# A new table of planned begins in a cross-attention and expert-FFN kernel on eight cores

## The chip, the cores and the metric

The kernel runs on the eight cores of one Trainium2 chip. Each core works alone on one sequence of the batch of eight; nothing is exchanged between cores. The metric is the device time of the slowest core in microseconds, as the median of several executions.

## The reference

```
x   = x + xattn(layernorm(x), ctx, ctx)        # x, ctx: (8, 1024, 512), float32
x   = x + ffn(layernorm(x))

xattn: q = Q@Wq+bq, k = C@Wk+bk, v = C@Wv+bv   # 16 heads of 32
       scores = q.k / sqrt(32), only |i-j| <= 128 is kept
       out = softmax(scores) @ v @ Wo + bo
ffn:   sel = sigmoid(x @ expert_sel.T)         # 16 experts, the 4 best are kept
       gates = chosen sel / their sum * route_scale
       out = sum over the chosen of gate * (relu(x @ keys[e]) @ values[e])
```

## The kernel before

Per core there is a sequence of 1024 tokens in 8 tiles of 128, in two blocks of 512. Every float32 product that needs accuracy is made of three products of split numbers: each operand is a high part (rounded by ScalarE, ACT) and a low part (the difference, made by VectorE, DVE, or GpSimd, POOL), and hi*hi, lo*hi and hi*lo are summed in one PSUM bank.

The stages are: tokens and context are loaded, the tokens are normed (ln_stats and ln_apply on DVE, ln_rstd on POOL), both are transposed on TensorE (PE; jobs "tx" and "tc") and projected to q, k and v (jobs "k", "q", "v", each in PARTS = 3 parts, begin and job). For each of 128 units (head and token tile) there are scores (score_rows or score on PE), the window mask with the row maximum (mask on DVE, L872), exp (ACT, L753), the reciprocal of the row sums (invert, DVE, L881, for two units), norm (POOL, L687), the transposition (turn, PE, L1106) and its evacuation (move, L525 on ACT or L527 on DVE, as MOVED_BY_ACT says), then pv on PE. Then come the output projection (out), residual and bias (res_bias on POOL, L694), the second layer norm (ln3_stats, ln3_rstd, ln3_apply at L912, turn2), the router (logits, sigmoid, choose, weigh at L950), and for each block 16 experts with hidden (PE, L1183), act_hi (ACT, L799), act_lo (DVE, L956), value (PE, L1208) and add (DVE, L968). All experts are computed; the gates of the ones that were not chosen are zero. The experts of the first block run beside the attention of the second.

The order of work is fixed ahead of time. streams() gives, for each kind of step, its steps in their fixed order. TIMES gives for each of them a planned begin in hundredths of a microsecond. all_steps() sorts all steps by that number into one list, items. The program of each engine then walks through items and issues only its own steps, each with the semaphore waits that it needs. The planned times are used for nothing else: an engine does not wait for them. What a different table changes is thus only in which order the kinds alternate on an engine (and in which order transfers are issued on SP's queue, and those that ACT issues on its own). An engine executes in order, so that a step that waits holds back all that stand behind it.

Places that matter below:

- SP (L578 to L651) issues load_rest (L589 to L591: bias_v and bias_o spread over 128 partitions, 256 KB each, and route_scale), load_sel (L587), load_weight (L548, after waits for the low parts of an earlier weight), load_tokens (L557: tokens 512 to 1023 in two transfers; first a wait until both halves of Wv have their low part), and store (L609 and L611: k or q to a scratch in HBM, after a wait for its evacuation).
- evac(v, t) (L855) waits at t = 0 for the three transfers of load_rest, and adds bias_v.
- weight_lo is made by DVE (L818) for the numbers in SPLIT_BY_DVE, and otherwise by POOL (L673): the first halves of Wq and Wv are POOL's. Part v(0) on PE waits for both halves of Wv.
- ln_stats(4) and later wait for the token loads (L833).
- The banks of PSUM for the jobs rotate: part v(3) can begin when evac(v, 1) has emptied its bank. hidden uses one bank: hidden(n+1, 0) waits until act_lo(n) has read it.
- store_out (L534) sends a finished tile of the output out; for the first block and every second tile of the second, ACT issues it (step final).

```
    for kind, steps in streams().items():
        timed += list(zip(TIMES.get(kind, (0,) * len(steps)), steps, strict=True))
    return [step for _, step in sorted(timed, key=lambda entry: entry[0])]
```

Of the kernel before, what the change touches and what calls it, by code (L numbers as in the profile page):

```python
# [67 lines left out]
        "job": (475, 590, 864, 1011, 1158, 1201, 1348, 1421, 1567, 1714, 1860, 2007, 2043, 2080, 2116, 2154, 2197,  # L68
# [5 lines left out]
        "round": (552, 667, 1332, 1425, 2066, 2124, 2182, 2240, 2298, 2346, 2394, 2442, 2490, 2555, 2615, 2758,  # L74
        3143, 3425, 3708, 4058, 4534, 5479, 7546, 8271, 8513, 8760, 9003, 9241, 9767, 10626, 12749, 13519),
        "evac": (616, 731, 1407, 1489, 2139, 2206, 2272, 2338, 2404, 2464, 2524, 2584, 2644, 2703, 2763, 2823,
        3216, 3498, 3781, 4131, 4833, 5552, 5662, 5988, 6227, 6791, 7052, 7677, 8356, 8587, 8824, 9069, 9305, 9852,
        10699, 11168, 11647, 12170, 12837, 13604),
# [9 lines left out]
        "ln_stats": (1549, 1650, 1796, 1897, 5872, 6548, 6851, 7489),
        "ln_rstd": (1664, 1765, 1911, 2012, 6055, 7116, 7170, 7604),
        "ln_apply": (1751, 1998, 2044, 2089, 7007, 7362, 7751, 7796),  # L90
        "sel": (2641,),
        "sel_split": (3282,),
        "score": (3883, 4137, 4454, 4899, 5198, 6470, 7168, 7725, 8064, 8326, 8770, 9263, 9822, 10409, 10743,
# [5 lines left out]
        "mask": (3958, 3992, 4026, 4060, 4229, 4287, 4334, 4382, 4557, 4604, 4652, 4699, 4991, 5038, 5086, 5133,  # L99
# [8 lines left out]
        "exp": (4009, 4116, 4166, 4215, 4293, 4353, 4414, 4474, 4621, 4682, 4742, 4802, 5238, 5298, 5359, 5419,  # L108
# [1125 lines left out]
```

## Time and profile before

| what | value |
|---|---|
| runs | 387.19 us median of 3 (386.85 to 387.31) |
| profiled execution, core 2 (slowest), first to last instruction | 385.0 us |
| spans of the eight cores in it | 382.6 to 385.0 us |
| PE busy | 375.6 us, 98% of the span |
| DVE busy | 286.1 us, 74% |
| ACT busy | 192.6 us, 50% |
| POOL busy | 180.1 us, 47% |
| moved by DMA | 42.71 MB, 111 GB/s in the mean |

The profile is of one execution and of its slowest core; times are counted from its first instruction. The runs' times contain what lies around the span too: 387.19 - 385.0 = 2.2 us. Busy shares are means over stages of different kinds: start-up with loads and DVE work, a long stretch of attention in which all engines take part, and expert products at the end.

### The profile page before, as it was taken

To read this page: it belongs to the slowest core of one execution; us is meant where nothing else is said; L and a number is where in the kernel's file an instruction comes from. 1 tells how busy PE (TensorE), PEld (TensorE's weight loads), DVE (VectorE), ACT (ScalarE), POOL (GpSimd) and SP (SyncE) were. 2 spreads that over 40 slices of the span, in tenths; PEclk is the share of its full clock that TensorE was granted. 3 is DMA by queue.
4 is the path that set the end of the run, shared out by engine and by line. 5 is a ranking of instruction groups with operands and counts; after the bars stand their busy time and mean duration, and the time that the engine had idled before them with its cause. 6 is when DMAs were issued, how large, how long until landed. Compare 5 with 4: busy or idle time off the path is not lost.

```text
span 385.0 us, 7118 instructions; the slowest of 8 cores (382.6 to 385.0 us)
## 1 busy us (share of the span) xinstructions
PE 375.6 (98%) x2266; PEld 299.3 (78%) x2266; DVE 286.1 (74%) x734; ACT 192.6 (50%) x482; POOL 180.1 (47%) x228
## 2 busy tenths in 40 slices
PE   7979999999999999999999999999999999999996
PEld 6967778776868787767888787788877888888884
DVE  3593786898869989979889677359777965765566
ACT  3272692589796895765566375212232332332220
POOL 2112273255534677765465555535633445445350
PEclk9998999999999999999999999999999999999999
DMA  7754628000487579158141215411332252545302
GB/s 194 214 169 143 113 74 247 1 3 3 165 174 185 150 206 216 39 94 207 50 93 47 78 60 163 121 46 41 97 65 74 83 154 67 132 139 136 85 0 111
DMA packets 38037, 42.71 MB, mean 111 GB/s; under 512 B 3424, under 2 KB 22880, under 8 KB 38000
## 3 DMA queue, kind: packets, MB, share of 16 engines
q1 hardware_dynamic: 37136, 40.68, 40.1%
q10 hardware_dynamic: 864, 1.57, 1.1%
q8 instruction: 19, 0.31, 0.4%
q14 instruction: 18, 0.15, 0.1%
HBM read 34.90 MB, written 6.82 MB: 108 GB/s over the span
## 4 chain that ended last, share of the span: by engine, by line
PE 85%; DVE 5%; DMA 3%; issue 2%; ACT 2%; SPq 1%; DVEq 0%; POOL 0%; ACTq 0%
PE bank L1183 22%; PE bank L1208 21%; PE bank L1106 10%; PE bank L1049 8%; PE bank L1145 6%; PE bank L1058 6%; PE bank L1126 5%; PE bank L1071 3%; PE bank L1090 3%; DMA x_in<-x_dram 3%; ACT probs L753 1%; PE bank L1163 1%; PE bank L1155 1%; DVE kq L846 1%; DVE ln_st L833 1%
## 5 line engine op out<-in xcount | busy, mean ns | idle before, releaser
L687 POOL TENSOR_SCALAR probs<-probs,row_inv 128x384 f32<-128x384 f32 (+1 forms) x128 | 72.4, 581 | 77.5 <-DVE row_inv L881 77.5
L968 DVE SCALAR_TENSOR_TENSOR x<-bank,gates,x 128x512 f32<-128x512 f32 x128 | 89.9, 743 | 15.1 <-PE bank L1208 14.4
L753 ACT ACTIVATE probs<-neg_scores,neg_max 128x384 f32<-128x384 f32 (+1 forms) x128 | 74.8, 589 | 12.0 <-DVE neg_max L872 10.9
L872 DVE CUSTOM_DVE_ANT_0 neg_scores<-bank,window 128x384 f32<-128x384 f32 (+1 forms) x128 | 62.8, 516 | 9.4 <-PE bank L1071 4.3
L705 POOL TENSOR_TENSOR values_lo<-raw_expert,values_hi 128x512 fp32r<-128x512 f32 x32 | 41.5, 1297 | 58.9 <-ACT values_hi L791 58.9
L1106 PE MATMUL bank<-ident,probs 128*128 128x128 f32 x352 | 51.8, 277 | 0.4 <-ACT probs_t L525 0.4
L799 ACT ACTIVATE active_hi<-bank 128x512 fp32r<-128x512 f32 x32 | 19.2, 599 | 65.3 <-PE bank L1183 49.0
L705 POOL TENSOR_TENSOR keys_lo<-raw_expert,keys_hi 128x512 fp32r<-128x512 f32 x32 | 41.4, 1294 | 21.1 <-ACT keys_hi L791 21.1
L1208 PE MATMUL bank<-values_hi,active_hi 128*128 128x512 f32 x128 | 50.8, 397 | 0.4 <-DVE x L968 0.4
L1183 PE MATMUL bank<-x_t_hi,keys_hi 128*128 128x512 f32 x128 | 51.1, 399 | 0.0
L1183 PE MATMUL bank<-x_t_hi,keys_lo 128*128 128x512 f32 x128 | 50.0, 390 | 0.0
L1208 PE MATMUL bank<-values_hi,active_lo 128*128 128x512 f32 x128 | 50.0, 390 | 0.0
L1208 PE MATMUL bank<-values_lo,active_hi 128*128 128x512 f32 x128 | 49.9, 390 | 0.0
L1183 PE MATMUL bank<-x_t_lo,keys_hi 128*128 128x512 f32 x128 | 49.9, 390 | 0.0
L1106 PEld LDWEIGHTS bank<-ident,probs 128*128 128x128 f32 x352 | 40.6, 141 | 11.5 <-DVE probs_t L527 2.6
L525 ACT COPY probs_t<-bank 128x384 f32<-128x384 f32 (+1 forms) x69 | 29.9, 455 | 32.3 <-PE bank L1106 28.6
L956 DVE SCALAR_TENSOR_TENSOR active_lo<-bank,active_hi 128x512 fp32r<-128x512 f32 x32 | 22.0, 687 | 28.5 <-ACT active_hi L799 28.4
L527 DVE COPY probs_t<-bank 128x384 f32<-128x384 f32 (+1 forms) x59 | 29.5, 512 | 6.1 <-PE bank L1106 5.3
L791 ACT CAST values_hi<-raw_expert 128x512 fp32r<-128x512 f32 x32 | 19.8, 619 | 22.2 <-PE bank L1208 22.1
L1183 PEld LDWEIGHTS bank<-x_t_hi,keys_hi 128*128 128x128 f32 x128 | 24.1, 188 | 5.5 <-DVE active_lo L956 0.4
L1208 PEld LDWEIGHTS bank<-values_hi,active_hi 128*128 128x128 f32 x128 | 24.1, 188 | 5.5 <-DVE x L968 0.8
L1183 PEld LDWEIGHTS bank<-x_t_hi,keys_lo 128*128 128x128 f32 x128 | 24.0, 188 | 5.2
(127 smaller groups left out, 667.1 us busy)
## 6 DMA issues: line engine op xcount, KB each, us to landing
raw_expert<-L_ffn_keys_dram SPq DMA_DIRECT2D x32, 256.0 KB, 3.0
raw_expert<-L_ffn_values_dram SPq DMA_DIRECT2D x32, 256.0 KB, 2.7
stack_k<-k_scratch SPq DMA_DIRECT2D x12, 320.0 KB, 8.7
stack_q<-q_scratch SPq DMA_DIRECT2D x12, 256.0 KB, 5.9
c_in<-ctx_dram SPq DMA_DIRECT2D x8, 256.0 KB, 8.1
x_in<-x_dram SPq DMA_DIRECT2D x4, 512.0 KB, 9.0
k_scratch<-k_stage SPq DMA_DIRECT2D x4, 512.0 KB, 8.6
q_scratch<-q_stage SPq DMA_DIRECT2D x4, 512.0 KB, 4.1
```

The lines of the kernel that those rows point to most:

```text
L525: eng.copy(dst, src).then_inc(pt_by_act, 1)
L527: eng.tensor_copy(dst, src).then_inc(pt_by_dve, 1)
L687: pool.tensor_scalar(p, p, row_inv[:, u % RING:u % RING + 1], 1.0, ALU.mult, ALU.mult).then_inc(normed, 1)
L705: pool.tensor_tensor(split_w[what][1][:, n % 2, :], raw_expert[number % NRAW][:], split_w[what][0][:, n % 2, :].bitcast(F32), ALU.subtract ...
L753: act.activation(probs[:, u % RING, lo:hi], neg_scores[:, u % NSM, lo:hi], ACT.Exp, bias=neg_max[:, u % RING:u % RING + 1], scale=-1.0, ac ...
L872: dve.tensor_tensor_reduce(out=neg_scores[:, u % NSM, lo:hi], in0=bank[score_ring(u)][:, lo:hi], in1=window[:, lo:hi], scale=-SCALE, scala ...
L968: dve.scalar_tensor_tensor(out=x2[blk][:, t, :], in0=bank[value_ring(n * TB + t)][:], scalar=gates[:, blk, t, e:e + 1], in1=x2[blk][:, t, ...
L1049: last = pe.matmul(dst[:], w[q][a][:, c, g * P:g * P + P], x_t[s][:, c] if q == "q" else c_t[s][:, half * TB:half * TB + TB, c], start=(m ...
L1058: last = pe.matmul(dst[:], c_t[s][:, t, c], w["v"][a][:, c, :], start=(m == 0), stop=(m == 3 * C - 1))
L1106: last = pe.transpose(bank[turn_ring(u)][:, col:col + P], probs[:, u % RING, col:col + P], ident[:])
L1183: last = pe.matmul(hidden_bank[:], split_w["keys"][a][:, n % 2, c * P:c * P + P], x2_t[blk][s][:, c, :], start=(c == 0 and m == 0), stop=( ...
L1208: last = pe.matmul(bank[value_ring(number)][:], active[a][:, n % 2, t * P:t * P + P], split_w["values"][v][:, n % 2, :], start=(m == 0), s ...
```

## The change

Only the table TIMES is replaced. The steps, their number, their sizes, their waits, the engine that makes each, and the order within a kind stay the same. Of the sorted list the following follows (numbers of steps that stand elsewhere relative to the others of their engine): PE 25 of 628, DVE 121 of 526, ACT 79 of 359, POOL 37 of 218, SP 10 of 97.

The core of the diff (the other rows of the table change by like amounts):

```diff
-        "load_weight": (961, 1421, 3087, 3727, 9241, 9286),
-        "weight": (715, 820, 1050, 1280, 2663, 3483, 4862, 4958, 12447, 12542),
-        "weight_lo": (790, 887, 1117, 1347, 2773, 3593, 4981, 5181, 12717, 12967),
-        "load_rest": (3772,),
-        "load_tokens": (5315, 5360),
...
-        "route": (16795, 17118, 17333, 28628, 29289, 29632),
...
+        "weight": (550, 649, 872, 1137, 2590, 2780, 4690, 4784, 11977, 12344),
+        "weight_lo": (624, 715, 937, 1211, 2699, 2888, 4832, 5003, 12174, 12577),
...
+        "load_rest": (720,),
...
+        "load_tokens": (5153, 5198),
...
+        "route": (16350, 16549, 16782, 28236, 28411, 29039),
```

The order of steps that comes out of it, where the prediction speaks of it (numbers in brackets are the step's own; unchanged neighbours are left out):

```
SP    before: load_context, load_sel, [Wq], ... load_weight(v,1), load_rest, store(k,1,1), load_tokens(2), load_tokens(3), store(k,2,1), store(k,3,1)
      after:  load_context, load_rest, load_sel, [Wq], ... load_weight(v,1), store(k,0,1), store(k,1,1), store(k,2,1), load_tokens(2), load_tokens(3), store(k,3,1)
ACT   before: weight(k,2), weight(k,3), round(tc,2)          after: weight(k,2), round(tc,2), weight(k,3)
DVE   before: weight_lo(k,2), weight_lo(k,3), evac(tc,2)     after: weight_lo(k,2), evac(tc,2), weight_lo(k,3)
POOL  before: norm(10), weight_lo(v,0), norm(11)             after: norm(10), norm(11), weight_lo(v,0)
DVE   before: evac(v,0), mask(16..18), move(10), ln_stats(4), invert(6,7), evac(v,1), mask(19), evac(v,2), invert(8), move(12,13), ln_stats(5), mask(20..22), evac(v,3), ln_stats(6), ...
      after:  mask(16..18), move(10), evac(k,3,1), invert(6,7), mask(19), evac(v,0), ln_stats(4), invert(8), ln_stats(5), ln_stats(6), ln_stats(7), evac(v,1), ln_apply(4,5), invert(9), evac(v,2), move(12,13), ...
PE    before: job(v,2), begin(v,3,0), begin(v,3,1), turn(12), turn(13), score_rows(20), turn(14)
      after:  job(v,2), turn(12), turn(13), score_rows(20), begin(v,3,0), begin(v,3,1), turn(14)
DVE   before: act_lo(0), invert(50), mask(103), choose(0), weigh(0), move(98), add(0,0)
      after:  invert(50), mask(103), choose(0), act_lo(0), weigh(0), add(0,0), move(98)
DVE   before: add(14,1), sigmoid(1), ... choose(1), add(15,3), act_lo(17), weigh(1), add(16,0)
      after:  add(14,1), logits_sum(1), sigmoid(1), choose(1), add(14,2), ... add(15,3), weigh(1), act_lo(17), add(16,0)
ACT   before: split(keys,18), act_hi(17), ... split(keys,20), final(0,0) ...
      after:  split(keys,18), split(values,17), final(0,0), final(0,1), final(0,2), final(0,3), act_hi(17)
PE    before: value(16,2), hidden(18,0), hidden(18,1), hidden(18,2), value(16,3)
      after:  value(16,2), value(16,3), hidden(18,0), hidden(18,1), hidden(18,2)
```

The remaining displacements are of the same kind, between 60 and 300 us: a mask, an exp, a norm, an evacuation or a splitting of expert weights stands one to four places earlier or later.

## Rows read from the trace of the kernel before

**Rows 1.** Spans and mean granted clock, of the slowest core.

```profile
core 2: 385.0 us, clock 0.996
```

**Rows 2.** By stretch: busy PE, PEld, DVE, ACT, POOL; PEclk, DMA share, GB/s.

```profile
20.00:30.00 10.00, 7.41 (x54) 5.81 (x53) 9.79 (x18) 7.54 (x13) 2.71 (x3) 1.00 0.43 136
30.00:40.00 10.00, 10.00 (x38) 8.07 (x37) 3.08 (x5) 2.77 (x4) 1.08 (x1) 0.83 0.49 146
...
340.00:360.00 20.00, 20.00 (x90) 16.55 (x89) 11.83 (x18) 6.16 (x11) 9.91 (x8) 1.00 0.48 130
```

**Rows 3.** PE's waits over the span: total us, times, longest.

```profile
PE bank L1208 <- DVE x L968: 0.4, 1, 0.4
```

**Rows 4.** SP's issues from 39.5 us, then landing times there.

```profile
39.79 0.37 SPq L548 DMA_DIRECT2D raw_weight<-L_xattn_Wv_dram  x1
...
41.83 0.43 SPq L591 DMA_DIRECT2D scale_col<-L_ffn_route_scale_dram  x1
...
raw_weight<-L_xattn_Wv_dram SPq DMA_DIRECT2D x1, 512.0 KB, 3.9
...
scale_col<-L_ffn_route_scale_dram SPq DMA_DIRECT2D x1, 0.5 KB, 9.2
```

**Rows 5.** Wq: issue, landing, then ACT, POOL and PE timelines.

```profile
13.82 1.43 SPq L548 DMA_DIRECT2D raw_weight<-L_xattn_Wq_dram  x2
...
raw_weight<-L_xattn_Wq_dram SPq DMA_DIRECT2D x2, 512.0 KB, 10.7
...
27.58 1.05 ACT L724 CAST wq_hi<-raw_weight 128x1024 fp32r<-128x1024 f32 x1
...
28.70 2.38 POOL L673 TENSOR_TENSOR wq_lo<-raw_weight,wq_hi 128x1024 fp32r<-128x1024 f32 x1 [6.77 <-ACT wq_hi L724]
...
33.69 0.60 PE L1049 MATMUL bank<-x_t_hi,wq_hi 128*128 128x512 f32 x1
```

**Rows 6.** Timelines of POOL, DVE and PE around 55 us.

```profile
51.72 0.59 POOL L687 TENSOR_SCALAR probs<-probs,row_inv 128x384 f32<-128x384 f32 x1 [0.28 <-DVE row_inv L881]
52.27 2.37 POOL L673 TENSOR_TENSOR wv_lo<-raw_weight,wv_hi 128x1024 fp32r<-128x1024 f32 x1
54.62 1.55 POOL L687 TENSOR_SCALAR probs<-probs,row_inv 128x384 f32<-128x384 f32 x1
...
54.32 1.40 DVE L818 TENSOR_TENSOR wv_lo<-raw_weight,wv_hi 128x1024 fp32r<-128x1024 f32 x1
...
55.87 0.47 PE L1058 MATMUL bank<-wv_hi,c_t_hi 128*128 128x512 f32 x1
```

**Rows 7.** Token loads: issue, landing; DVE and PE timelines at 61 to 68.

```profile
55.80 0.89 SPq L557 DMA_DIRECT2D x_in<-x_dram  x2
56.74 0.61 SPq L609 DMA_DIRECT2D kq<-k_stage  x1
...
x_in<-x_dram SPq DMA_DIRECT2D x2, 512.0 KB, 7.1
...
61.83 0.69 DVE L833 BATCH_NORM_STATS2 ln_st<-x_in 128x6 f32<-128x512 f32 x1 [0.31 <-DMA x_in<-x_dram]
...
63.03 0.67 DVE L855 TENSOR_TENSOR v_all<-bank,bias_v 128x512 f32<-128x512 f32 x1
...
66.32 0.82 PE L1106 MATMUL bank<-ident,probs 128*128 128x128 f32 x6
67.06 0.80 PE L1090 MATMUL bank<-kq 32*128 32x384 f32 x12
```

**Rows 8.** Timelines of DVE and PE at 176 to 180 us.

```profile
176.17 2.96 DVE L950 TENSOR_SCALAR gates<-gates_own,row 128x16 f32<-128x16 f32 x4
...
179.51 0.73 DVE L968 SCALAR_TENSOR_TENSOR x<-bank,gates,x 128x512 f32<-128x512 f32 x1
...
180.30 0.50 PE L1208 MATMUL bank<-values_hi,active_hi 128*128 128x512 f32 x1 [0.43 <-DVE x L968]
```

**Rows 9.** Timeline of DVE at 300 us.

```profile
300.94 2.79 DVE L950 TENSOR_SCALAR gates<-gates_own,row 128x16 f32<-128x16 f32 x4
```

More of the change, by code:

```diff
@@ L67 @@
 TIMES = {
-        "job": (475, 590, 864, 1011, 1158, 1201, 1348, 1421, 1567, 1714, 1860, 2007, 2043, 2080, 2116, 2154, 2197,
[5 rows of a table removed]
[L74 to L77, printed above, removed]
@@ L88 @@
[L88 to L93, printed above, removed]
[5 rows of a table removed]
-        "mask": (3958, 3992, 4026, 4060, 4229, 4287, 4334, 4382, 4557, 4604, 4652, 4699, 4991, 5038, 5086, 5133,
[8 rows of a table removed]
-        "exp": (4009, 4116, 4166, 4215, 4293, 4353, 4414, 4474, 4621, 4682, 4742, 4802, 5238, 5298, 5359, 5419,
[8 rows of a table removed]
@@ L117 @@
-        "invert": (4198, 4280, 4481, 4549, 4757, 4899, 5973, 5980, 6287, 7000, 7307, 7744, 7890, 7897, 8422, 8430,
[4 rows of a table removed]
-        "norm": (4223, 4268, 4314, 4359, 4507, 4563, 4619, 4676, 4782, 4839, 4925, 5282, 5998, 6109, 6165, 6221,
[8 rows of a table removed]
-        "turn": (4399, 4422, 4527, 4833, 4856, 4972, 5006, 5104, 5142, 5254, 5288, 5511, 6393, 6427, 6543, 6577,
[8 rows of a table removed]
-        "move": (4447, 4764, 4799, 4907, 4941, 5052, 5090, 5164, 5201, 5313, 5824, 5824, 6453, 6500, 6602, 6640,
[8 rows of a table removed]
-        "load_stack": (10386, 11663, 13834, 16420),
[3 rows of a table removed]
@@ L153 @@
-        "o_hi": (7894, 9532, 10804, 13356, 15873, 17790, 21428, 23776),
-        "o_lo": (8047, 9987, 11817, 13420, 15948, 18507, 21492, 24068),
-        "load_res": (13101, 22966),
-        "raw": (12155, 13744, 13789, 14124, 15766, 16375, 16748, 17415, 17596, 17852, 18500, 18784, 19021, 19484,
[4 rows of a table removed]
-        "split": (13884, 14888, 16302, 17214, 17326, 17652, 18300, 18351, 18620, 19168, 19219, 19820, 20542, 20593,
[4 rows of a table removed]
-        "split_lo": (15632, 16241, 16614, 17281, 17462, 17718, 18366, 18650, 18887, 19350, 19475, 20128, 20608,
[4 rows of a table removed]
@@ L171 @@
-        "out": (13686, 13778, 13972, 14168, 14259, 14350, 14784, 14893, 14996, 15200, 15303, 15407, 24249, 24340,
-        24772, 24999, 25090, 25318, 25681, 25772, 25864, 26860, 26952, 27111),
-        "hidden": (16457, 16614, 16682, 16768, 17149, 17422, 17490, 17558, 17866, 17934, 18002, 18156, 18390,
[8 rows of a table removed]
-        "act_hi": (16938, 17704, 18250, 18837, 19613, 20372, 20998, 22138, 22782, 23560, 24258, 25024, 26116,
-        26861, 27724, 28202, 29013, 29508, 30052, 30665, 31210, 31755, 32232, 32776, 33389, 33866, 34411, 34956,
@@ L184 @@
-        35500, 36045, 36590, 37135),
-        "act_lo": (17003, 17768, 18314, 18970, 19677, 20519, 21167, 22203, 22846, 23625, 24322, 25088, 26309,
-        27135, 27799, 28266, 29096, 29572, 30117, 30730, 31274, 31819, 32296, 32841, 33454, 33930, 34475, 35089,
-        35565, 36179, 36654, 37199),
-        "value": (17217, 17354, 17661, 17730, 18088, 18242, 18310, 18526, 18595, 18811, 18879, 19040, 19245, 19416,
[8 rows of a table removed]
-        "add": (17489, 17555, 17876, 17942, 18181, 18375, 18441, 18630, 18765, 18904, 19031, 19133, 19338, 19738,
[8 rows of a table removed]
@@ L206 @@
-        "final": (30205, 33490, 33535, 33580, 37605, 37671, 37737, 37803),
-        "res_bias": (13859, 13984, 14412, 14986, 24193, 25265, 25835, 27102),
-        "out_evac": (14090, 14572, 15123, 15526, 24889, 25435, 26182, 27236),
[6 rows of a table removed]
-        "logits": (16196, 28176),
-        "logits_evac": (16404, 28393),
-        "logits_turn": (16525, 28498),
-        "logits_sum": (16676, 28541),
-        "router_exp": (16763, 28569),
-        "route": (16795, 17118, 17333, 28628, 29289, 29632),
+        "job": (52, 395, 481, 881, 1025, 1069, 1213, 1284, 1428, 1572, 1716, 1860, 1896, 1932, 1968, 2004, 2048, 2102,
[4 rows of a table added]
@@ new lines @@
+        "round": (415, 501, 1089, 1277, 1923, 1980, 2036, 2093, 2150, 2198, 2246, 2294, 2342, 2423, 2483, 2543, 3014,
+        3295, 3563, 3909, 4375, 5270, 7345, 8027, 8266, 8502, 8746, 8977, 9508, 10105, 12439, 13171),
+        "evac": (477, 564, 1152, 1339, 2018, 2084, 2149, 2215, 2281, 2341, 2401, 2460, 2520, 2580, 2640, 2700, 3086,
+        3367, 3636, 3982, 4618, 5343, 5487, 6012, 6170, 6517, 6792, 7417, 8111, 8350, 8565, 8809, 9046, 9594, 10404,
+        10879, 11344, 11838, 12512, 13251),
@@ new lines @@
+        "store": (2096, 2162, 2228, 2293, 3164, 3714, 4697, 5421, 9673, 10483, 12590, 13329),
+        "load_weight": (900, 1291, 2940, 3014, 8983, 9028),
+        "weight": (550, 649, 872, 1137, 2590, 2780, 4690, 4784, 11977, 12344),
+        "weight_lo": (624, 715, 937, 1211, 2699, 2888, 4832, 5003, 12174, 12577),
+        "load_context": (540,),
+        "load_sel": (855,),
+        "load_rest": (720,),
+        "load_x": (450, 495),
+        "load_tokens": (5153, 5198),
+        "ln_stats": (1430, 1532, 1678, 1780, 5586, 5695, 5808, 5910),
@@ new lines @@
+        "ln_rstd": (1543, 1645, 1792, 1893, 5752, 5851, 5922, 6023),
+        "ln_apply": (1633, 1882, 1927, 1972, 6072, 6118, 6578, 6623),
+        "sel": (2523,),
+        "sel_split": (2759,),
+        "score": (3735, 3984, 4292, 4724, 5015, 6085, 6948, 7495, 7825, 8080, 8528, 9010, 9551, 10125, 10468, 10911,
[5 rows of a table added]
+        "mask": (3807, 3842, 3876, 3911, 4072, 4130, 4177, 4225, 4387, 4434, 4482, 4530, 4812, 4860, 4907, 4955, 5182,
[7 rows of a table added]
+        "exp": (3859, 3968, 4018, 4068, 4131, 4192, 4253, 4314, 4446, 4507, 4568, 4629, 4952, 5087, 5148, 5209, 5327,
[7 rows of a table added]
@@ new lines @@
+        "invert": (4048, 4122, 4320, 4379, 4577, 4700, 5409, 5416, 5687, 6163, 6669, 6722, 7234, 7483, 8177, 8184,
[4 rows of a table added]
+        "norm": (4067, 4112, 4158, 4203, 4340, 4396, 4452, 4508, 4597, 4653, 4720, 4776, 5428, 5484, 5540, 5596, 5707,
[7 rows of a table added]
+        "turn": (4239, 4261, 4364, 4660, 4682, 4796, 4829, 4936, 4973, 5071, 5108, 5336, 6010, 6043, 6340, 6373, 6772,
[8 rows of a table added]
+        "move": (4287, 4328, 4585, 4708, 4741, 4878, 4915, 5013, 5050, 5135, 5286, 5389, 6231, 6278, 6393, 6430, 6970,
[8 rows of a table added]
+        "load_stack": (10105, 11001, 13023, 15316),
[3 rows of a table added]
@@ new lines @@
+        "o_hi": (7517, 9278, 10484, 12732, 15532, 16853, 20996, 23414),
+        "o_lo": (7774, 9487, 10795, 12896, 15596, 17719, 21350, 23476),
+        "load_res": (12712, 22583),
+        "raw": (11838, 11883, 11928, 11973, 14180, 14362, 14667, 16814, 16940, 17505, 17760, 18271, 18509, 18739,
[4 rows of a table added]
+        "split": (13533, 13946, 13997, 16615, 16667, 17306, 17561, 18015, 18132, 18540, 18788, 19353, 19718, 20071,
[4 rows of a table added]
+        "split_lo": (14047, 14229, 14534, 16681, 16807, 17372, 17627, 18138, 18376, 18606, 18854, 19419, 19971, 20137,
[4 rows of a table added]
@@ new lines @@
+        "out": (13336, 13427, 13619, 13811, 13902, 13993, 14416, 14525, 14628, 14828, 14931, 15034, 23867, 23958,
+        24391, 24619, 24711, 24802, 25303, 25395, 25691, 25919, 26079, 26667),
+        "hidden": (16070, 16246, 16314, 16422, 16804, 17074, 17143, 17211, 17511, 17579, 17648, 17871, 18110, 18178,
[8 rows of a table added]
+        "act_hi": (16566, 17358, 17966, 18490, 19266, 20022, 20617, 21772, 22361, 23041, 23894, 24646, 25649, 26626,
+        27308, 27830, 28588, 29136, 29842, 30458, 31005, 31552, 32031, 32578, 33194, 33673, 34220, 34767, 35314,
@@ new lines @@
+        35861, 36409, 36956),
+        "act_lo": (16721, 17432, 18031, 18554, 19330, 20087, 20700, 21836, 22425, 23105, 23957, 24750, 25715, 26689,
+        27378, 27894, 28715, 29463, 29906, 30521, 31069, 31616, 32095, 32642, 33257, 33736, 34283, 34901, 35378,
+        35925, 36472, 37019),
+        "value": (16872, 17006, 17284, 17396, 17734, 17802, 17957, 18037, 18247, 18464, 18532, 18693, 18898, 19070,
[8 rows of a table added]
+        "add": (17205, 17318, 17493, 17559, 17829, 17910, 18091, 18199, 18390, 18615, 18680, 18788, 18993, 19244,
[8 rows of a table added]
@@ L221 @@
+        "final": (28913, 28958, 29003, 29052, 37422, 37488, 37554, 37619),
+        "res_bias": (13468, 13594, 13867, 14354, 23282, 23409, 23535, 23661),
+        "out_evac": (13736, 14124, 14752, 15152, 24509, 24920, 25809, 26816),
[6 rows of a table added]
+        "logits": (15804, 27803),
+        "logits_evac": (16007, 28006),
+        "logits_turn": (16182, 28123),
+        "logits_sum": (16230, 28215),
+        "router_exp": (16296, 28248),
+        "route": (16350, 16549, 16782, 28236, 28411, 29039),
 }
```

5 lines of the change are left out of this document (removed), and 194 rows, old and new, of the table TIMES.

## Prediction, made before the changed kernel was run

> **What bounds the kernel now.** I read the spans of the cores first: core 2 is the slowest and the profiled one, 385.0 us from first to last instruction [rows 1]. The runs shown have a median of 387.19 us, so 2.2 us lie around the span; I keep them fixed, and make every sum as a shift of core 2's span that is then added to 387.19. A measurement of this kernel can tell 0.2%, or 0.77 us, from no change: "faster" means under 386.4, "slower" over 388.0.
>
> Next come the busy times in stretches [rows 2]. Between 340 and 360 us PE is busy for 20.00 of 20 us with 90 matmuls, so one takes 0.22 us, and nothing waits there. Between 20 and 30 us PE has only 7.41 us of work and DVE 9.79 of 10: there DVE is the bound, and PE waits for what it evacuates. Between 30 and 40 us PE is always busy, but the mean granted clock is 0.83: about a third of the stretch ran at 1.2 GHz instead of 2.4 (10 x 0.17 x 2 = 3.4 us), right after the stretch in which PE had idled. Outside start-up the list of PE's waits names none longer than that for x on DVE, 0.4 us [rows 3]. So a new order can gain little: the instructions stay the same, PE is full nearly everywhere, and what it can win is a few short waits and perhaps the half-clock stretch. It can lose wherever a step on which PE relies now stands behind something longer. The question is thus not how much work moves but which of the moved steps is the last one that PE waits for.
>
> **The change, part by part.** Only TIMES differs, and with it the sort in all_steps. Within a kind the order stays; between kinds 25 of PE's 628 steps, 121 of 526 on DVE, 79 of 359 on ACT, 37 of 218 on POOL and 10 of 97 on SP are displaced. I went through every displaced group on each engine and priced those behind which something can be late.
>
> *Start-up on ACT and DVE.* round(tc,2) and evac(tc,2) now run ahead of the third Wk piece. That makes one early product later and one transposed tile earlier, both in the time in which DVE is the bound anyway (9.79 of 10 us [rows 2]): 0. Its cover is that saturation; if it were gone, one weight_lo ahead or behind is at most some tenths.
>
> *load_rest on SP.* The three broadcasts (bias_v, bias_o, scale) were issued behind the second Wv half. They now go out ahead of load_sel and of both Wq halves. Price of the block: that Wv half was issued at 39.79 and took 3.9 us to land, so 43.7; the last of the block was issued at 41.83 and took 9.2, so 51.0: up to 7.3 us of transfers [rows 4]. Its lower bound is what the Wv half, of the same 512 KB, took all in all: 3.9 us. What waits: Wq was issued at 13.82 and landed 10.7 us later at 24.5; ACT rounded its first half at 27.58, 3.1 us after it was there; POOL's wq_lo began at 28.70 and took 2.38, ending at 31.1, and PE's first product with Wq began at 33.69, 2.6 us later [rows 5]. Slack is 3.1 + 2.6 = 5.7 us. So the cost is 0 at 3.9 us and 7.3 - 5.7 = 1.6 at 7.3. The block of 7.3 us ran beside other loads and stores, the start-up is less mixed, so I stand nearer to the low end: **+0.3** (0 to +1.6). The expert selection matrix shifts by the same block, but is used later than it lands by more than that. Behind this, POOL and DVE no longer find the DMA queues filled by the broadcasts between 44 and 51 us: nobody waited there, 0.
> The Trainium skill, page "DMA: Bandwidth & Descriptors", section "Specifications", says that transfers from 512 bytes up run at line rate, with a limit of about 358 GB/s for HBM per core; by that rule the 0.52 MB would take 1.5 us (an estimate from that page) and the sum would lack this term. The rows above disagree with such a rate for this block, and the measurement decides.
>
> *norm(11) and weight_lo(v,0) on POOL.* norm(11) now stands ahead. In the rows POOL's wv_lo ran at 52.27 for 2.37 us, norm(11) at 54.62 for 1.55 us, and DVE's wv_lo, the other half, at 54.32 for 1.40 us [rows 6]. PE's first product of v began at 55.87, right behind that last one. A norm takes 0.59 us elsewhere; while DVE's two-input subtraction runs it takes 1.55. So the two engines keep one another out. That DVE too is slowed is not in these rows, but its subtraction and POOL's read and write the same kind of tile. With norm(11) ahead, POOL's wv_lo slides back by about 0.6 us and lies for 0.9 us beside DVE's: DVE's half ends near 56.4 instead of 55.7, and v begins about **+0.5** late, on every core (0 if it overlaps freely; +0.8 if it excludes fully). PE has nothing else to do then: the next steps in its program are v's parts.
>
> *ln_stats(4) to (7) on DVE, and the stores ahead of the token loads on SP.* Before, the four were spread among evacuations. Now they stand together ahead of evac(v,1), and queued behind them are evac(v,1), evac(v,2), move(12) and move(13). ln_stats waits for the token loads: the first was issued at 55.80 and there at 61.83, where DVE had waited 0.31 us for it; the median of the two, so their mean, is 7.1 us, and with the second issued 0.5 us behind the first that one landed near 64.5 [rows 7]. One ln_stats lasts up to 1.1 us (from 61.83, with the evacuation of v that followed it and two short reciprocals beginning at 63.03), an evac(v) 0.67. So in the landings of before, stats 4 and 5 are through in time, 6 and 7 go to 66.7, evac(v,1) to 67.4. PE wants that bank for v(3), whose parts began eight matmuls of 0.227 us ahead of the transposes of 66.32, at 64.50; those transposes and the score rows of 67.06, twice 0.74 us, now stand ahead of it [rows 7], so it is due at 66.0. That makes +1.4. But the landings change too: behind the token loads came, from 56.74 on, the k stores that SP had kept back behind its wait for Wv, and they shared the queues with the tokens. Two of them, with a load_rest that is long done, now go out ahead. If the second load lands by 63.1, nothing is lost. I take **+0.4** (0 to +1.4), nearer to the low end since the token loads compete with fewer stores.
>
> *170 to 190 us.* In the one named wait, PE stood 0.43 us at 180.30 for x on DVE, because add(0,0) at 179.51 was behind weigh(0), which held DVE from 176.17 for 2.96 us [rows 8]. The router steps now come earlier and act_lo(0) behind choose(0). The wait goes (-0.43), and hidden(1,0) has one smaller in its place: net **-0.25** (0 to -0.6).
>
> *weigh(1).* It took 2.79 us at 300.94 [rows 9] and stood behind act_lo(17); now it stands ahead of it, and the four out stores of the first block stand ahead of act_hi(17) on ACT. Weigh begins earlier too, as choose(1) moved ahead of add(14,2). Followed, act_lo(17) ends near 302.0, and hidden(18,0), which writes the bank that act_lo reads, begins near 302.2, since value(16,3) now comes first: 0, with +0.6 as the bound, if weigh lasts a little longer.
>
> *The rest.* res_bias, split_lo and raw loads at 130 to 260 us: POOL and SP are early there, and PE waits for neither. In several places a transpose stands behind one longer DVE step, and elsewhere one short wait goes: each is at most about an evacuation (0.67 us [rows 7]), of both signs. Taken together 0, bounded by +-0.7.
>
> **Sum** on core 2: +0.3 + 0.5 + 0.4 - 0.25 = +0.95. So 387.19 + 0.95 = **388.1 us**.
>
> **Rivals.**
> *The half-clock stretch goes (faster).* Its place is 30 to 34 us; 3.4 us at 1.2 GHz lose 1.7 us of PE's work [rows 2], of which a part is taken back by waits just behind. Mechanism: the new start-up gives PE a tile earlier, so that it idles less between 20 and 30, and the slowest cores keep 2.4 GHz. For: the stretch follows PE's idling, and core 2's mean clock of 0.996 [rows 1] is that one stretch. Against: DVE stays saturated, and nothing of its work is taken away. Price -1.7, with +0.5 for the POOL step and -0.25 for weigh(0): 387.19 - 1.45 + something given back of 0.3, about 386.0. It decides if over 0.8 us of the stretch goes on the slowest core.
> *DVE parks on the tokens (slower).* The second load lands at 64.5, v(3) is 1.4 late, and the transposes behind evac(v,2) another +0.5: 387.19 + 0.3 + 0.5 + 1.9 - 0.25 = 389.6. For: nothing bounds the landing. Against: the stores that move ahead.
> *Wq late behind load_rest (slower).* 387.19 + 1.6 + 0.5 + 0.4 - 0.25 = 389.4. It decides if the block takes over 5.7 us.
> *Nothing of it shows (no change).* PE's queue has more slack than I see from one execution, another core becomes the slowest, and the small gains outweigh: 387.2.
>
> **Numbers.** Forecast (small sum of waits) 0.38; half-clock stretch gone, or short waits gone beyond the costs 0.27; no change 0.20; tokens 0.08; Wq 0.07. Of the forecast about a quarter lies below 388.0, for its terms could each be smaller. So faster 0.27; same 0.20 + 0.10 = 0.30; slower 0.28 + 0.15 = 0.43. Range: from 386.1, about the clock rival, to 389.6, the token rival.
>
> **What would show it.** Right: the broadcasts land before Wq, and Wq's rounding is at 28 us or later; POOL's wv_lo beside DVE's, both over their durations of before, v's first product at 56.3 or later against the steps before it; a DVE wait for x_in between 62 and 65 with PE waiting for evac(v,1); no wait at weigh(0). Wrong: PE's first v product not later than before, no wait at v(3), a clock of 1.00 in 30 to 40 us on core 2, or new PE waits of over 0.5 us at places that I priced at nothing, above all behind weigh(1) and in the second block's layer norm.

## The result, and the profile after

The changed kernel took 394.61 us in the median of 6 executions (393.89 to 396.93), beside 386.91 us for the kernel before: ratio 1.0202, 95% interval 1.0178 to 1.0225. It is 7.7 us slower; the forecast was 388.1 us with a range up to 389.6, so the sign was right and the size was not in the range. In any kernel here some executions show a lower clock on one or both dies and take 15 to 50 us longer; the ratios leave them out, and where an experiment had almost no others, it has no ratio.

The profiled execution is the slowest of the six, 396.93 us. The spans of its cores, which lay between 382.6 and 385.0 us before, now lie far apart, and the clock is lower:

```profile
core 2: 388.0 us, clock 0.996
core 3: 391.0 us, clock 0.991
core 4: 387.1 us, clock 0.994
core 5: 395.1 us, clock 0.985
core 6: 393.2 us, clock 0.978
core 7: 388.5 us, clock 0.991
```

Every core does the same work, so the reader should ask at once what differs between them. The traces show two things: when transfers land, and the clock. Not all of the lower clock stands behind a wait. On core 6 it is 0.93 in a stretch in which PE was busy throughout, and 0.93 on core 7 too:

```profile
300.00:320.00 20.00, 20.00 (x85) 16.54 (x85) 14.19 (x31) 6.22 (x12) 8.96 (x7) 0.93 0.43 132
```

The list of PE's waits on core 5 (total, times, longest) puts two names at the top that were not in the list before, where x on DVE with 0.4 us was the longest outside start-up [rows 3]:

```profile
PE bank L1151 <- DVE x_norm L908: 3.3, 1, 3.3
PE bank L1054 <- DVE v_all L851: 2.6, 1, 2.6
PE bank L1045 <- DVE c_t_lo L857: 1.5, 1, 1.5
...
PE bank L1179 <- DVE active_lo L952: 0.7, 1, 0.7
...
PE bank L1054 <- DVE wv_lo L814: 0.4, 1, 0.4
```

(Line numbers are 4 lower than before.) The first is turn2(0,0), the transposition of the first normed row tile of the second layer norm, near 150 us. All eight cores have it: 3.22, 3.24, 2.80, 2.99, 1.34, 3.26, 2.92 and 1.67 us on cores 0 to 7. Core 3 is a plain example. Its timeline on DVE, with the idle time ahead of a step in brackets:

```profile
147.25 0.08 DVE L868 DVE_READ_ACCUMULATOR2_ANT neg_max<- 128x1 f32 x1
151.20 1.53 DVE L908 TENSOR_SCALAR x_norm<-x,mv,rs 128x512 f32<-128x512 f32 x1 [3.87 <-DMA q_scratch<-q_stage]
152.65 0.68 DVE L890 TENSOR_TENSOR x<-bank,x 128x512 f32<-128x512 f32 x1
```

and on PE:

```profile
148.29 1.50 PE L1122 MATMUL bank<-probs_t,v_all 128*32 128x128 f32 x24
152.78 1.11 PE L1151 MATMUL bank<-ident,x_norm 128*128 128x128 f32 x4 [2.99 <-DVE x_norm L908]
```

DVE waits 3.87 us for a **store**, q_stage to q_scratch. ln3_apply(0,0) writes x2_norm, and x2_norm lies at the same address as q_stage (both at KiB 98), so the step first waits until the last q stage has gone out (`wait_stored(dve, "q", GROUPS - 1)`). Why it goes out late is in SP's timeline of the same core:

```profile
132.14 0.37 SPq L607 DMA_DIRECT2D q_scratch<-q_stage  x1
133.28 0.37 SPq L630 DMA_DIRECT2D x<-x_dram  x1
136.08 1.54 SPq L621 DMA_DIRECT2D stack_q<-q_scratch  x3
137.67 1.61 SPq L621 DMA_DIRECT2D stack_k<-k_scratch  x3
139.69 0.56 SPq L607 DMA_DIRECT2D q_scratch<-q_stage  x1
```

The store at 139.69 stands behind the six transfers of load_stack(6). Its own entry among the landings of 139.0 to 140.5 us:

```profile
q_scratch<-q_stage SPq DMA_DIRECT2D x1, 512.0 KB, 11.5
```

In the kernel before, core 3 issued it ahead of load_stack(6), and its SP timeline and its landings read:

```profile
137.77 0.36 SPq L611 DMA_DIRECT2D q_scratch<-q_stage  x1
...
139.81 1.54 SPq L625 DMA_DIRECT2D stack_q<-q_scratch  x3
```

```profile
q_scratch<-q_stage SPq DMA_DIRECT2D x1, 512.0 KB, 3.5
```

3.5 us to landing then, 11.5 now. That is one of the 10 steps displaced on SP. The prediction has no line for it, and the list of new orders ahead of it, which names no step of SP behind 60 us, leaves it out too.

The store is not the whole of the wait. On core 0, DVE was free to go on at 149.96 us, and x_norm then took 2.82 us instead of the 0.64 of before; POOL, on this core, subtracts and adds for keys_lo and x from 150.00 to 152.49 us:

```profile
149.96 2.82 DVE L908 TENSOR_SCALAR x_norm<-x,mv,rs 128x512 f32<-128x512 f32 x1 [2.78 <-DMA q_scratch<-q_stage]
```

On the eight cores x_norm took 1.53 to 2.82 us. The residual rows (load_res), issued just ahead of the stack loads, landed later too, 7.3 to 10.4 us after their issue against 5.9 to 7.8 before, and on core 0 PE waits 1.0 us more for the sum made with them (L1141).

Behind the wait the clock falls. Busy times of core 3 by stretch (columns as in [rows 2]):

```profile
140.00:150.00 10.00, 9.79 (x69) 7.50 (x68) 6.50 (x25) 8.28 (x25) 7.59 (x10) 1.00 0.99 211
150.00:160.00 10.00, 7.22 (x35) 6.56 (x36) 8.41 (x22) 2.88 (x8) 7.22 (x10) 0.83 0.31 86
340.00:360.00 20.00, 20.00 (x90) 16.57 (x89) 12.51 (x19) 5.82 (x10) 9.85 (x8) 1.00 0.37 105
```

From 150 to 160 us the mean granted clock is 0.83, that is, about 3.4 us at 1.2 GHz, and PE is busy for only 7.22 us. On cores 0 to 3 and 6 (waits of 2.80 to 3.24 us) such a stretch follows; on cores 4, 7 and 5 (1.34, 1.67 and 3.26) the clock stays at 1.00. What it costs here is small. From turn2(0,0) to the end of PE's last product there are 234.4 to 234.9 us on cores 0 to 3, and 234.1 on cores 4 and 5, which had no fall behind it: 0.4 to 0.8 us. Before, the same distance was 232.3 to 232.4 us, so that 1.8 us are lost behind turn2(0,0) without the clock. From 340 us on all is as before [rows 2].

The second name is v(3) waiting for evac(v,1). On core 5, DVE and then PE:

```profile
63.06 0.69 DVE L829 BATCH_NORM_STATS2 ln_st<-x_in 128x6 f32<-128x512 f32 x1 [3.77 <-DMA x_in<-x_dram]
64.19 0.69 DVE L829 BATCH_NORM_STATS2 ln_st<-x_in 128x6 f32<-128x512 f32 x1
...
66.24 0.69 DVE L829 BATCH_NORM_STATS2 ln_st<-x_in 128x6 f32<-128x512 f32 x1
67.25 0.68 DVE L851 TENSOR_TENSOR v_all<-bank,bias_v 128x512 f32<-128x512 f32 x1
```

```profile
64.54 0.80 PE L1086 MATMUL bank<-kq 32*128 32x384 f32 x12
67.99 0.80 PE L1054 MATMUL bank<-wv_hi,c_t_hi 128*128 128x512 f32 x1 [2.64 <-DVE v_all L851]
```

DVE is parked for 3.77 us on the token load, works off four ln_stats, and only then empties the bank: the token rival of the prediction, on one core of eight in full. The other cores waited 0 to 0.95 us there. On core 5 this wait too was followed by half clock (0.86 in the mean of 60 to 70 us, 0.80 in 70 to 80 us, together about 6.8 us at 1.2 GHz). Here PE had work throughout, and it shows: from the first product of v(3) to the point where PE was ready for turn2(0,0) there are 86.0 us on core 5, and 82.7 to 83.0 on cores 2, 3, 4, 6 and 7. Less a wait of 0.4 us that lies between, the fall cost 2.6 to 2.9 us. Core 5 is the slowest of this execution, and the wait and the fall there are a part of why.

### The profile page after: what moved, and what is told of

Its sections match the earlier page's. It is cut to its first block, busy times and chain, and to the rows that moved or that the text cites. A ratio compares the mean times of both kernels' runs of the same rounds, so it can differ in the third digit from the quotient of the medians.

```text
span 395.1 us, 7118 instructions; the slowest of 8 cores (387.1 to 395.1 us)
## 1 busy us (share of the span) xinstructions
PE 378.8 (96%) x2266; PEld 301.9 (76%) x2266; DVE 287.7 (73%) x734; ACT 195.1 (49%) x482; POOL 178.6 (45%) x228
## 3 DMA queue, kind: packets, MB, share of 16 engines
q10 hardware_dynamic: 864, 1.57, 1.1%
## 4 chain that ended last, share of the span: by engine, by line
PE 82%; DVE 8%; DMA 5%; issue 3%; ACT 1%; DVEq 0%; POOL 0%; ACTq 0%; SPq 0%
PE bank L1179 22%; PE bank L1204 21%; PE bank L1045 9%; PE bank L1102 9%; PE bank L1122 4%; PE bank L1054 4%; PE bank L1141 4%; DMA q_scratch<-q_stage 3%; PE bank L1086 2%; PE bank L1067 2%; DMA x_in<-x_dram 2%; DVE ln_st L829 1%; PE bank L988 1%; PE bank L1036 1%; DVE c_t_lo L857 1%
## 5 line engine op out<-in xcount | busy, mean ns | idle before, releaser
L683 POOL TENSOR_SCALAR probs<-probs,row_inv 128x384 f32<-128x384 f32 (+1 forms) x128 | 70.5, 568 | 85.9 <-DVE row_inv L877 85.7
L1102 PE MATMUL bank<-ident,probs 128*128 128x128 f32 x352 | 52.7, 279 | 0.5 <-ACT probs_t L521 0.4
L1102 PEld LDWEIGHTS bank<-ident,probs 128*128 128x128 f32 x352 | 41.7, 142 | 11.7 <-issue 2.3
```

Source lines behind the costliest of these rows:

```text
L683: pool.tensor_scalar(p, p, row_inv[:, u % RING:u % RING + 1], 1.0, ALU.mult, ALU.mult).then_inc(normed, 1)
L1102: last = pe.transpose(bank[turn_ring(u)][:, col:col + P], probs[:, u % RING, col:col + P], ident[:])
```

## Experiments

Theory A: the store behind the stack loads, with the clock's fall, is most of the loss. Theory B: the token loads with the four ln_stats, and small waits, are. The experiments e1 to e4, e5 to e8 and e9 to e12 ran on three different chips, the kernel before each time beside them; across these groups only ratios are compared. Each edit goes into all_steps, behind the sort; a pair (step, anchor) puts the step directly ahead of the anchor, and each pair touches one engine's order only:

```diff
+    for step, ahead_of in MOVES:
+        order.remove(step)
+        order.insert(order.index(ahead_of), step)
```

Where whole stretches are set back, FROM_OTHER names an engine with the first and the end number of its steps, which then take the order of the other kernel's table.

### The store ahead of the stack loads

```diff
+MOVES = ((("store", "q", 3, 1), ("load_stack", 6)),)      # on the changed kernel
```

> The changed kernel, with store(q,3,1) issued ahead of load_stack(6) again, all else as changed. Theory A (the stack loads, now ahead of that store on SP, delay its landing by some 6 us, ln3_apply(0,0) and with it turn2(0,0) wait for it, and the clock falls after the wait): the wait at turn2(0,0) of 1.3 to 3.3 us is under 0.5 us, most half-clock stretches near 150 us are gone, and the time is 389.0 to 391.0 us. Theory B (the token loads with the four ln_stats, and small waits, carry the loss): the time stays at 393 us or above.

Measured: 388.83 us in the median, ratio 1.0047 (1.0029 to 1.0065), against 1.0202. Three quarters of the loss (1.55 of 2.02%) hang on one transposed pair on SP. The time is just under the range of theory A. turn2(0,0) waits 0.0 on all eight cores, no core has half clock near 150 us, and the spans are back to 383.6 to 387.2 us. The landing of the store on core 2:

```profile
q_scratch<-q_stage SPq DMA_DIRECT2D x1, 512.0 KB, 3.3
stack_q<-q_scratch SPq DMA_DIRECT2D x1, 256.0 KB, 5.3
```

### The same pair alone, in the kernel before

```diff
+MOVES = ((("load_stack", 6), ("store", "q", 3, 1)),)      # on the kernel before
```

> The kernel before, with load_stack(6) issued ahead of store(q,3,1), all else as before. Theory A: store(q,3,1) lands 9 to 11 us after its issue instead of 4, turn2(0,0) waits 2 to 3 us, and the time is 390 to 392.5 us. Theory B: it stays within 0.5 us of the kernel before.

There is no ratio. The lowest of its four times is 391.29 us, within theory A's range, and that execution has spans of 385.3 to 389.4 us. The store lands 9.9 to 12.8 us after its issue, and turn2(0,0) waits 0.63 to 3.14 us. PE on core 3, and the stretch behind it:

```profile
151.41 0.97 PE L1167 MATMUL bank<-ident,x_norm 128*128 128x128 f32 x4 [3.14 <-DVE x_norm L924]
```

```profile
150.00:160.00 10.00, 8.59 (x41) 7.39 (x42) 9.06 (x31) 4.65 (x12) 5.54 (x9) 0.83 0.11 35
```

So the pair brings the wait by itself, without the rest of the table, and on five of eight cores (waits of 1.86 to 3.14 us) the clock's fall. With x_norm at 0.55 us on every core, the store alone makes the wait here. From turn2(0,0) to the end of PE's last product there are 233.8 to 234.4 us on the cores with the fall and 233.8 on the three without: here too the fall costs at most 0.6 us, and the wait, with the work that DVE has fallen behind by, costs the rest. Theory A holds in both directions for the store; for the clock it gave too large a part. The time of this experiment rests on one execution and its spans.

### The stretch of the v products set back

```diff
+FROM_OTHER = (("POOL", 16, 31), ("ACT", 43, 71), ("DVE", 64, 106), ("PE", 68, 74))   # on the changed kernel
```

> The changed kernel, with the order of before on POOL, ACT, DVE and PE in the stretch of the v products (about 50 to 80 us), SP's order as changed. Theory A: the waits at v(0) (0.4 us) and v(3) (0 to 2.6 us) are gone, the rest stays, and the time is 392.5 to 394.3 us. Theory B: it is 389 to 391 us.

Measured: 392.65 us, ratio 1.0152 (1.0111 to 1.0193). The waits at v(0) and v(3) are gone on all cores, turn2(0,0) still waits up to 3.25 us. It is theory A's number; theory B's is out. In this trace the late residual rows show as well: on cores 3 and 5 they landed 12.0 and 12.1 us after their issue, and PE waited 2.6 and 2.8 us for the sum made with them, and then 0 and 0.4 us at turn2(0,0).

### load_rest late again

```diff
+MOVES = ((("load_rest",), ("store", "k", 0, 1)),)         # on the changed kernel
```

> The changed kernel, with load_rest issued behind load_weight(v,1) again, all else as changed. Both theories: the Wq loads land some 3 to 4 us earlier, q(0,0) begins no earlier by more than 0.3 us, and the time is 394 to 395 us. If load_rest had a part in the loss, the time is under 393 us.

There is no ratio, and nothing follows from its time. The same question was put to the kernel without the big wait:

```diff
+MOVES = ((("store", "q", 3, 1), ("load_stack", 6)), (("load_rest",), ("store", "k", 0, 1)))
```

> The changed kernel with store(q,3,1) ahead of load_stack(6), and load_rest behind load_weight(v,1) again. If the early broadcasts cost nothing: q(0,0) begins at 33.4 to 35.5 us as before, and the time is 388.3 to 389.3 us. If they cost: under 388 us, with q(0,0) earlier by half a microsecond or more in the median of the cores.

Measured: 389.33 us, ratio 1.0078 (1.0049 to 1.0107), at the upper end of the range for broadcasts that cost nothing, so nothing is gained by the late load. From the traces, first half of Wq, us: 

```
                      landing on cores 0 to 7                                 PE's first product with Wq, median
load_rest early (e1)  25.8 24.4 26.9 27.7 24.0 27.3 24.9 23.8   median 25.4   31.9
load_rest late (e8)   22.7 23.1 23.8 21.2 21.7 25.0 22.9 21.4   median 22.8   31.9
```

The early broadcasts do push Wq back, by 2.6 us in the median (1.5 us of it because SP issues Wq that much later), and the slack of 5.7 us that the prediction had worked out takes it. Only in single cases does it run out: on core 3 of the changed kernel, Wq landed at 29.4 us and PE waited 0.4 us for POOL's wq_lo. The selection matrix, which stands behind the broadcasts too, was late on single cores: PE waited 0.6 us for it on core 7 of the next experiment, and 0.7 us on core 6, the slowest, of the one with POOL's order set back.

### The store and the v stretch

```diff
+MOVES = ((("store", "q", 3, 1), ("load_stack", 6)),)
+FROM_OTHER = (("POOL", 16, 31), ("ACT", 43, 71), ("DVE", 64, 106), ("PE", 68, 74))
```

> The changed kernel with store(q,3,1) ahead of load_stack(6) and with the order of before on POOL, ACT, DVE and PE in the stretch of the v products. If the q store and the v stretch are all of the loss: no wait at v(0), v(3) and turn2(0,0), the wait of 0.75 us at hidden(1,0) stays, and the time is within 0.5 us of the kernel before (386.7 to 387.4 us). If a third part of the change costs time in a place not yet seen: 388 us or more.

Measured: 388.40 us, ratio 1.0047 (1.0032 to 1.0062). The waits at v(0), v(3) and turn2(0,0) were all gone, and the ratio was still that of the first experiment, so the two parts are not all of the loss, and there is a third. PE's distance from turn2(0,0) to hidden(1,0), which is 25.6 us on every core before, was 27.3 to 28.1 us here, and 26.9 on six cores of the first experiment, 27.6 and 28.4 on the other two. Those are the cores on which the residual rows (load_res) landed over 7.5 us after their issue, and there ln3_apply(0,0) took 1.4 us instead of 0.7 (in this kernel 1.2 on one core, 1.4 on seven). Here that was so on all eight cores, which would hide what the waits of the v stretch are worth; "The v stretch by itself" measures them with this part gone.

### act_lo(0) ahead of choose(0)

```diff
+MOVES = ((("store", "q", 3, 1), ("load_stack", 6)), (("act_lo", 0), ("choose", 0)))
 FROM_OTHER = (("POOL", 16, 31), ("ACT", 43, 71), ("DVE", 64, 106), ("PE", 68, 74))
```

> As the one before, and act_lo(0) ahead of choose(0) again: the wait at hidden(1,0) goes, a wait for x at value(0,2) may come back. Expected 386.3 to 387.1 us, at most 0.6 us below the one before; if the router's order is worth nothing, equal to it.

Measured: ratio 1.0014 (0.9995 to 1.0032), 0.33% or 1.3 us under the one before. The intervals just touch. The fall is twice the 0.6 us expected at most, and the median, 387.82 us, is above the range. The wait of 0.75 us at hidden(1,0) is gone on all cores, and none came back at value(0,2). The distance from turn2(0,0) to hidden(1,0) falls to 25.95 us on four cores, and stays at 26.7 to 27.6 on the four where the residual came late. One of those is core 4; POOL first:

```profile
143.63 1.29 POOL L889 TENSOR_TENSOR x<-x,bias_o 128x512 f32<-128x512 f32 x1
144.88 0.54 POOL L893 TENSOR_TENSOR rs<-mv,half_neg 128x1 f32<-128x1 f32 x1
145.40 1.27 POOL L900 TENSOR_TENSOR keys_lo<-raw_expert,keys_hi 128x512 fp32r<-128x512 f32 x1
```

and DVE:

```profile
145.53 1.43 DVE L1107 TENSOR_SCALAR x_norm<-x,mv,rs 128x512 f32<-128x512 f32 x1 [1.17 <-POOL rs L893]
```

POOL's order of the changed kernel puts norm(78) to norm(80) and res_bias(0,2) ahead of ln3_rstd(0,0) (the row "rs"), for which DVE sits idle 1.17 us, and then split_lo directly beside DVE's x_norm, which takes 1.43 us instead of the 0.64 of before.

### POOL's order set back

```diff
 MOVES = ((("store", "q", 3, 1), ("load_stack", 6)), (("act_lo", 0), ("choose", 0)))
+FROM_OTHER = (("POOL", 16, 31), ("ACT", 43, 71), ("DVE", 64, 106), ("PE", 68, 74), ("POOL", 87, 119))
```

> The changed kernel with four things as before: store(q,3,1) ahead of load_stack(6), the stretch of the v products, act_lo(0) ahead of choose(0), and now POOL's order from res_bias(0,0) to norm(97). Theory: POOL's order of the changed kernel (three norms and res_bias(0,2) ahead of ln3_rstd(0,0), then split_lo beside DVE's ln3_apply) costs up to 1.7 us on cores whose residual rows land late. With it back, ln3_apply(0,0) takes 0.6 to 0.7 us on every core, hidden(1,0) begins 25.9 to 26.1 us after turn2(0,0) on every core, and the time is 386.0 to 386.7 us, a little under the kernel before. If the third part sits elsewhere: 387.3 us or more.

Measured: 385.53 us, ratio 0.9979 (0.9967 to 0.9991): 0.8 us under the kernel before, and the fastest of all. It is under the expected range; on the chip of e5 to e8 the kernel before took 386.97 us, here 386.21. The distance is 25.9 to 26.0 us on every core (with two score steps more in it than before). From turn2(0,0) to the end of PE's last product it is now 231.8 to 231.9 us, and was 232.3 to 232.4 before: with the wait at value(0,2) gone, 0.5 of the 0.8 us gained over the kernel before lie there. In one more detail the expectation missed: ln3_apply(0,0) takes 1.16 us on every core, not 0.6 to 0.7. DVE and POOL on core 4 show why; POOL's residual addition now lies beside it, but DVE no longer waits ahead of it:

```profile
145.10 1.16 DVE L1107 TENSOR_SCALAR x_norm<-x,mv,rs 128x512 f32<-128x512 f32 x1
```

```profile
143.72 0.55 POOL L893 TENSOR_TENSOR rs<-mv,half_neg 128x1 f32<-128x1 f32 x1 [0.82 <-DVE mv L1096]
...
144.69 1.29 POOL L889 TENSOR_TENSOR x<-x,bias_o 128x512 f32<-128x512 f32 x1
```

### ln3_rstd late, alone, in the kernel before

```diff
+MOVES = tuple((step, ("ln3_rstd", 0, 0)) for step in (("norm", 78), ("norm", 79), ("norm", 80), ("res_bias", 0, 2)))
```

> The kernel before, with norm(78) to norm(80) and res_bias(0,2) ahead of ln3_rstd(0,0) on POOL. Theory: cores whose residual rows land over 7.3 us after their issue lose up to 1 us behind turn2(0,0), others nothing: 387.0 to 388.2 us. Rival (the split_lo beside ln3_apply is what costs, not the later ln3_rstd): within 0.3 us of the kernel before.

Measured: ratio 1.0024 (1.0012 to 1.0036). The cost is there, with no split_lo beside ln3_apply, which takes 0.55 us; but it falls on all cores alike (distance 26.6 us, +1.0); the theory had it only on those with a late residual. DVE on core 6:

```profile
147.03 0.55 DVE L924 TENSOR_SCALAR x_norm<-x,mv,rs 128x512 f32<-128x512 f32 x1 [2.00 <-POOL rs L710]
```

### The v stretch by itself

```diff
 MOVES = ((("store", "q", 3, 1), ("load_stack", 6)), (("act_lo", 0), ("choose", 0)))
+FROM_OTHER = (("POOL", 87, 119),)
```

> As the first of these four, but with the changed order in the stretch of the v products. It isolates that stretch: v(0) waits 0.4 us on every core, v(3) up to 1.4 us on cores with late tokens, less 0.3 us that the new order saves behind: 0.5 to 1.5 us above the first of these four, 386.8 to 388.0 us. If the stretch is worth nothing: equal to it.

Measured: ratio 1.0021 (1.0006 to 1.0036), against 0.9979 with the stretch set back: 0.42%, or 1.6 us, a little more than the 0.5 to 1.5 us expected. v(0) waits 0.38 to 0.41 us on every core, v(3) 0 on four cores and 0.56 to 1.57 us on the others. The slowest core has the largest wait (core 2):

```profile
PE bank L1253 <- DVE v_all L1050: 1.6, 1, 1.6
```

### weight_lo(v,0) ahead of norm(11)

```diff
+MOVES = ((("store", "q", 3, 1), ("load_stack", 6)), (("weight_lo", "v", 0), ("norm", 11)))
```

> The changed kernel with store(q,3,1) ahead of load_stack(6), and POOL's weight_lo(v,0) ahead of norm(11). If the overlap of POOL's and DVE's subtraction is what makes v(0) wait: its wait of 0.4 us goes on every core, DVE's subtraction is back at 1.4 us or less, and the cores where v(3) does not wait for the tokens end 0.4 us earlier: 388.0 to 388.8 us, against 388.8. If not, the wait stays.

The wait at v(0) goes on every core. In the changed kernel POOL's and DVE's halves overlapped on core 3, and the first product waited:

```profile
53.69 1.81 DVE L814 TENSOR_TENSOR wv_lo<-raw_weight,wv_hi 128x1024 fp32r<-128x1024 f32 x1
```

```profile
55.65 0.47 PE L1054 MATMUL bank<-wv_hi,c_t_hi 128*128 128x512 f32 x1 [0.40 <-DVE wv_lo L814]
```

In this experiment, on core 4:

```profile
52.77 1.36 DVE L826 TENSOR_TENSOR wv_lo<-raw_weight,wv_hi 128x1024 fp32r<-128x1024 f32 x1
```

The time did not follow: 388.94 us, ratio 1.0052 (1.0034 to 1.0070), equal to the first experiment within the intervals, and 0.14 us above the range expected. The 0.4 us is smaller than this comparison tells apart, and the parts found later (tokens, POOL) sit on the slowest cores.

### Three parts put into the kernel before

```diff
+MOVES = ((("load_stack", 6), ("store", "q", 3, 1)), (("norm", 78), ("ln3_rstd", 0, 0)), (("norm", 79), ("ln3_rstd", 0, 0)),
+         (("norm", 80), ("ln3_rstd", 0, 0)), (("res_bias", 0, 2), ("ln3_rstd", 0, 0)))
+FROM_OTHER = (("POOL", 16, 31), ("ACT", 43, 71), ("DVE", 64, 106), ("PE", 68, 74))
```

> The kernel before with the three suspected parts of the change alone: load_stack(6) ahead of store(q,3,1); the changed order on POOL, ACT, DVE and PE in the stretch of the v products; on POOL norm(78) to norm(80) and res_bias(0,2) ahead of ln3_rstd(0,0). If they are nearly the whole loss of 7.7 us: 392.5 to 395.5 us. If they are less than they seem and act only with the rest of the change: under 392 us.

Measured: 391.92 us, ratio 1.0157 (1.0127 to 1.0188). The time is under the 392 us that was named for parts that are less than they seem, but the kernel before took 386.21 us here and 386.97 on the chip of e5 to e8. By the ratio the result lies at the lower end of the other range (392.5 / 386.97 = 1.0143), so this run does not decide between the two. Three parts make some 1.6 of the 2.0%. turn2(0,0) waits 0.57 to 2.50 us, against 1.34 to 3.26 in the changed kernel, and x_norm takes 0.55 us on every core, against 1.53 to 2.82: the slowing of x_norm beside POOL's early split_lo is not in it, nor is the order of act_lo(0), which was worth 0.33% elsewhere. Whether these two close the gap was not run.

## Why the prediction was wrong, step by step

**What failed.** The step is "The rest": "POOL and SP are early there, and PE waits for neither", priced at 0 with a bound of 0.7 us. Two things of it cost time. On SP, load_stack(6) had passed store(q,3,1): 1.55% of the 2.02% went when that alone was put back. POOL's order from res_bias(0,0) on was worth another 0.35%, between two experiments on different chips whose intervals do not meet. The step had looked at who waits for res_bias, split_lo and raw loads, but not at who waits for the store, and a store's waiter is not a reader: it is the next writer of the same memory, ln3_apply(0,0). The view that would have shown it was at hand, SP's timeline at 139 us with the 3.5 to 4.0 us of the store's landing.

**load_rest**: 0.3 predicted, nothing measured in the time, 0.4 us of wait on one core of the changed kernel. The slack was right; that the selection matrix is never late was not (0.6 and 0.7 us on single cores); the price of the block came out at 2.6 us, under both bounds taken (3.9 and 7.3 us). By the line rate of the Trainium skill, page "DMA: Bandwidth & Descriptors", section "Specifications", it would be 1.5 us (an estimate from that page). The measured 2.6 us lies between that and the lower bound of 3.9 that the prediction took from a busy stretch, so its doubt of the rule went too far.

**norm(11) and weight_lo(v,0)**: right in mechanism and nearly in size, 0.35 to 0.44 us of wait on every core against 0.5. Only DVE's half grew, from 1.37 to 1.41 us before to 1.76 to 1.85; POOL's took 2.36 to 2.38 as before, where both were to be slowed.

**Four ln_stats ahead of evac(v,1)**: right in mechanism, too small. Predicted +0.4 (0 to 1.4), measured 0 to 1.0 us, and 2.6 on core 5 (up to 1.8 in the experiments). With v(0), the stretch cost 0.42% or 1.6 us where 0.9 was summed. The argument that the tokens would compete with fewer stores did not bring them in time on the slowest core, and with eight cores it is the worst landing that counts, not the nearest row of one core.

**170 to 190 us**: the wait at value(0,2) went as said, but hidden(1,0) waited 0.75 us behind choose(0), and putting act_lo(0) back gained 0.33%. So -0.25 had the wrong sign; the wait that came was called smaller than the one that went (0.43 us), and was larger.

**weigh(1) and the out stores**: hidden(18,0) waits 0 on all eight cores, as predicted.

**The clock**: the rival had it that the half-clock stretch near 30 us goes on core 2, and it went there:

```profile
30.00:40.00 10.00, 10.00 (x54) 7.99 (x54) 4.61 (x5) 2.07 (x3) 1.04 (x1) 1.00 0.51 172
```

But that does not hang on the table. In the profile before, five of the eight cores have such a stretch (1, 2, 3, 4 and 7), in the changed kernel six (all but 2 and 7), and in the first experiment, with the start-up of the changed kernel, three (1, 2 and 4). What the rival did not have was a new stretch near 150 us on five cores and one near 70 us on core 5. A wait of 3 us was priced nowhere, so these were not either: 0.4 to 0.8 us near 150 us, 2.6 to 2.9 on core 5 behind 67 us.

## What to carry to other kernels

When a table of orders changes, go through SP's list first and for each displaced transfer ask who overwrites its source, not only who reads its target: a 0.5 MB store put behind 1.7 MB of loads landed in 11.5 us instead of 3.5. On eight cores, price a wait on a transfer by the latest landing of any core. Parts of a regression hide one another: a part is best measured in the kernel from which the others are already gone.

## What was not expected of the hardware

In the changed kernel a single idle stretch of PE of 2.6 to 3.3 us was followed by 3.4 to 6.8 us at 1.2 GHz on six of seven occasions (cores 0 to 3 and 6 at 150 us, core 5 at 67 us; not core 5 at 157 us), and one of 1.3 or 1.7 us was not. The length of the wait alone does not tell: with three parts put into the kernel before, waits of 1.46 and 1.56 us (cores 0 and 6) were followed by such a stretch, and one of 1.53 us (core 2) was not. And DVE's x_norm, one 128x512 float32 instruction, took 0.55 us at its shortest, 1.16 beside POOL's residual addition, 1.43 beside POOL's subtraction, and 2.82 where POOL did one right behind the other. The Trainium skill, page "GPSIMD Engine Reference", section "Specifications", says that GpSimd shares its SBUF interfaces with VectorE, with contention where VectorE's instruction runs in a 2-port mode or has two SBUF inputs. For wv_lo on DVE, which has two, the traces agree (1.76 to 1.85 us instead of 1.37 to 1.41); x_norm reads one tensor, and in which mode it ran no row shows.
